# A flag for each batch: bounds of the second batch taken during attention, loads of q and k ahead of the other stores

## The edit

The bound, the flag and the general path are now one for each batch. Ahead of attention only the first batch's bounds are taken; the second batch's are taken in steps 1 to 3, its flag is written in step 11, read after step 12 (TensorE) or 13, and branched on at step 32. The rest of the split (`qk_r`) moves from `probs` to a free part of `toep`. The queue loads q and k of the first half before it stores the parts of the later chunks. v of the first half is projected and saved before the later transposes, and GpSimd adds its bias between the splits. Two of three warm-up groups ahead of the flag are gone. Bodies of the general path are left out below.

```diff
 SCATTER = {5: [(0, 0, 8), (0, 8, 9)], 6: [(0, 9, 12)], 7: [(0, 12, 15)], 8: [(0, 15, 16), (1, 0, 3)], 9: [(1, 3, 5)],
            10: [(1, 5, 8), (1, 8, 9)], 11: [(1, 9, 12)], 12: [(1, 12, 16)]}
 V_GROUP = PAIRS
+BOUND_STEPS = {1: [(2, 0)], 2: [(2, 1)], 3: [(3, 0), (3, 1)]}
+FLAG_STEP = GROUPS + PAIRS - 1
 BIAS_STEPS = 13, 14
 RING = 4
...
         tanh_g = room[:, at:at + 2 * DFF].rearrange("p (r d) -> p r d", r=2)
         gated = sb("gated", [P, 2, DFF])
-        qk_r = probs[:, 0:2, :].rearrange("p n (s t) -> p n s t", s=2)
+        qk_r = toep[:].rearrange("p h t -> p (h t)")[:, 2 * HG * NEAR:2 * HG * NEAR + 4 * CHUNK].rearrange(
+            "p (n s t) -> p n s t", n=2, s=2)
         const_sb = probs[0:1, 2, 0:SEQ // 2].bitcast(BF16)
...
+        sh_f = probs[0:1, 2, :], late_room[0:1, 0:SEQ]
+        sh_b = [a.bitcast(BF16).rearrange("p (r t) -> p r t", t=SEQ) for a in (
+            probs[0:1, 4:6, :].rearrange("p a t -> p (a t)"), late_room[0:1, 2 * SEQ:4 * SEQ])]
...
             store_parts(0)
             sp.wait_ge(far_ready, 2 * PARTS)
             sp.dma_start(far_dram, far).then_inc(far_stored, 16)
-            store_parts(1)
             sp.wait_ge(parts_stored[0], 32)
             sp.wait_ge(shift_stored, 16)
             load_q(0, 0)
             sp.wait_ge(far_stored, 16)
             load_k(0, 0)
+            store_parts(1)
+            store_parts(2)
             sp.wait_ge(parts_stored[1], 32)
             load_k(0, 1)
             load_q(0, 1)
-            store_parts(2)
             store_parts(3)
             sp.wait_ge(flag_ready, 1)
             fast = sp.value_load(fast_i[0:1, 0:1], min_val=0, max_val=1)
             with sp.If(fast < 1):
...
+                load_general(0)
...
+                if s == NHG * GROUPS:
+                    with sp.If(fast_late < 1):
+                        load_general(1)
                 step(s // GROUPS, s % GROUPS)
+                if s == FLAG_STEP + 2:
+                    sp.wait_ge(flag_ready, BATCH)
+                    fast_late = sp.value_load(fast_i[0:1, 1:2], min_val=0, max_val=1)
...
                 for s, done in ((0, split_q), (1, split_k)):
                     pool.wait_ge(mid_saved, 2 * n + s + 1)
                     pool.tensor_tensor(part[:, s, 2, t], qk_r[:, n % 2, s, :], part[:, s, 1, t], ALU.subtract).then_inc(done, 1)
-            split_rest(0)
-            split_rest(1)
-            split_rest(2)
-            split_rest(3)
...
+            split_rest(0)
+            pool.wait_ge(b3_ready, 1)
+            pool.tensor_tensor(b3_r[:], b123_sb[:, GV:BIASES], b3_p[:, 0, :], ALU.subtract).then_inc(b3_ready, 1)
+            pool.iota(xn_row[:].bitcast(I32)[:, :, D], pattern=[[P, TILES]], base=0, channel_multiplier=1).then_inc(ids_ready, 1)
+            link(pool.memset(free_rows[:], 0.0))
+            pool.iota(free_rows[:].bitcast(I32)[:, :, D], pattern=[[P, RING]], base=TOPK * TOK, channel_multiplier=1).then_inc(zeros_ready, 1)
+            split_rest(1)
             pool.wait_ge(ld_bv, 16)
             for n in range(HALVES):
                 add_value_bias(n)
+            split_rest(2)
+            split_rest(3)
...
+                if s == NHG * GROUPS:
+                    with pool.If(fast_late < 1):
+                        total_general(1)
...
-            for n in (0, 2):
-                save_xt(n)
-                save_xt(n + 1)
-                if n == 0:
-                    root(1)
+            save_xt(0)
+            save_xt(1)
+            root(1)
+            save_qk(0)
+            save_mid(0)
+            save_qk(1)
+            act.wait_ge(v_clear, 1)
+            for n in range(HALVES):
+                save_v(n)
+            act.wait_ge(ld_b123, 16)
+            act.activation(b3_p[:, 0, :], b123_sb[:, GV:BIASES], ACT.Copy).then_inc(b3_ready, 1)
+            act.wait_ge(rstd_ready, BATCH)
+            act.activation(std0[:], rstd[:], ACT.Exp).then_inc(std_ready, 1)
+            act.activation(before[:], before_f, ACT.Copy).then_inc(before_ready, 1)
+            save_mid(1)
+            save_xt(2)
+            save_xt(3)
+            act.wait_ge(b3_ready, 2)
+            act.activation(b3_p[:, 1, :], b3_r[:], ACT.Copy).then_inc(b3_ready, 1)
+            for n in (2, 3):
                 save_qk(n)
                 save_mid(n)
-                save_qk(n + 1)
-                save_mid(n + 1)
-            def save_v(n, bank):
-                act.wait_ge(v_ready, n + 1)
-                act.activation(v_heads[:, CT * n:CT * (n + 1), :, 0:DK], ps[:, bank, :].rearrange("p (t h d) -> p t h d", h=HEADS, d=DK),
-                               ACT.Copy).then_inc(v_saved, 1)
-            for n in range(HALVES):
-                save_v(n, n)
-            act.activation(before[:], before_f, ACT.Copy).then_inc(before_ready, 1)
-            act.wait_ge(ld_b123, 16)
-            act.activation(b3_p[:, 0, :], b123_sb[:, GV:BIASES], ACT.Copy).then_inc(b3_ready, 1)
-            act.wait_ge(b3_ready, 2)
-            act.activation(b3_p[:, 1, :], b3_r[:], ACT.Copy).then_inc(b3_ready, 1)
-            act.activation(std0[:], rstd[:], ACT.Exp).then_inc(std_ready, 1)
-            act.wait_ge(split_q, NCH)
-            act.wait_ge(split_k, NCH)
             act.wait_ge(const_stored, 16)
             act.wait_ge(far_stored, 16)
             act.wait_ge(ext_stored, 32)
...
+            def bound(n, side):
+                dve.wait_ge(qk_saved, 2 * n + side + 1)
+                return dve.tensor_reduce(absmax[:, side, n:n + 1], part[:, side, 0, n * CHUNK:(n + 1) * CHUNK], AX, ALU.max, apply_absolute_value=True)
+            def weigh_bound(b):
+                link(dve.tensor_reduce(sq2[:], absmax[:, :, b * HALVES:(b + 1) * HALVES], AX, ALU.max))
+                dve.tensor_tensor(sq2[:], sq2[:], sq2[:], ALU.mult).then_inc(bound_ready, 1)
+            def compare_bound(b):
+                sums = ps[0:HEADS, SUM_BANKS[b], SUM_COL[b]:SUM_COL[b] + 2]
+                dve.wait_ge(sum_ready, b + 1)
+                link(dve.tensor_copy(okc[:, 0:1], sums[:, 0:1]))
+                link(dve.tensor_tensor(okc[:, 2:3], sums[:, 1:2], okc[:, 0:1], ALU.mult))
+                link(dve.tensor_tensor(okc[:, 2:3], okc[:, 2:3], okc[:, 4:5], ALU.is_le))
+                dve.tensor_tensor(okc[:, 5:6], okc[:, 2:3], okc[:, 3:4], ALU.mult).then_inc(ok_ready, 1)
+            def set_flag(b):
+                dve.wait_ge(count_ready, b + 1)
+                dve.tensor_scalar(fast_i[:, b:b + 1], ps[0:1, SUM_BANKS[b], SUM_COL[b] + 8:SUM_COL[b] + 9], HEADS - 0.5, None, ALU.is_ge).then_inc(flag_ready, 1)
             dve.wait_ge(ld_bqk, 16)
-            for n in (0, 2):
-                split(n)
-                if n == 0:
-                    normalise_input(1)
-                else:
-                    largest(0)
-                    places(0)
-                split(n + 1)
-                if n == 0:
-                    bias_room()
-                bound(n)
-                last = bound(n + 1)
-                if n == 0:
-                    save_logits(0)
+            split(0)
+            normalise_input(1)
+            split(1)
+            bias_room()
+            for n in range(HALVES):
+                for side in range(2):
+                    last = bound(n, side)
             link(last)
-            link(dve.tensor_reduce(sq2[:], absmax[:], AX, ALU.max))
-            dve.tensor_tensor(sq2[:], sq2[:], sq2[:], ALU.mult).then_inc(bound_ready, 1)
-            dve.wait_ge(sum_ready, 1)
-            link(dve.tensor_copy(okc[:, 0:1], ps[0:HEADS, SUM_BANK, 0:1]))
-            link(dve.tensor_tensor(okc[:, 2:3], ps[0:HEADS, SUM_BANK, 1:2], okc[:, 0:1], ALU.mult))
-            link(dve.tensor_tensor(okc[:, 2:3], okc[:, 2:3], okc[:, 4:5], ALU.is_le))
-            dve.tensor_tensor(okc[:, 5:6], okc[:, 2:3], okc[:, 3:4], ALU.mult).then_inc(ok_ready, 1)
-            dve.wait_ge(count_ready, 1)
-            dve.tensor_scalar(fast_i[:], ps[0:1, SUM_BANK, 8:9], HEADS - 0.5, None, ALU.is_ge).then_inc(flag_ready, 1)
+            weigh_bound(0)
+            save_logits(0)
+            compare_bound(0)
+            split(2)
+            set_flag(0)
+            largest(0)
+            places(0)
+            split(3)
             def weigh():
                 dve.wait_ge(wexp_ready, 1)
...
                     step(0, g, {0: lambda: save_logits(1), 1: lambda: largest(1), 2: lambda: places(1)})
                 else:
                     step(0, g)
+                for n, side in BOUND_STEPS.get(g, []):
+                    bound(n, side)
             dve.wait_ge(ld_toep_rest, 16 * (NHG - 1))
             for s in range(GROUPS, ITERS * GROUPS):
                 it, g = s // GROUPS, s % GROUPS
+                if s == NHG * GROUPS:
+                    with dve.If(fast_late < 1):
+                        maximum_general(1)
                 step(it, g)
+                if s == FLAG_STEP - 1:
+                    weigh_bound(1)
+                    compare_bound(1)
```

(203 more changed lines are left out.)

24 lines of the change are left out of this document (5 added, 19 removed).

## What the kernel has to compute

```python
def layer(x, ...):                       # x: 2 x 1024 x 128
    xn = layernorm(x)
    q, k, v = split(xn @ W_qkv + b_qkv)  # 16 heads of 8
    scores = q @ k.T / sqrt(8) + rel_bias[clip(i - j + 128, 0, 256)]
    attn = softmax(scores) @ v
    logits = xn @ Wg.T                   # 8 experts, the best 2 of each token
    moe = sum over the best 2 of w * (silu(xn @ W1 + b1) * (xn @ W2 + b2)) @ W3 + b3
    return x + (attn @ W_out + b_out) + moe
```

## The kernel as it stood

| what | value |
|---|---|
| median of three runs | 348.38 us |
| profiled execution | 347.52 us, span 345.7 us |
| TensorE busy | 327.1 us (95%) |
| ScalarE busy | 297.4 us (86%) |
| VectorE busy | 236.4 us (68%) |
| GpSimd busy | 205.2 us (59%) |
| granted TensorE clock | 1.00 |
| a store of parts, 384 KB, issue to landing | 3.9 us |

### Its profile

How to read it: one execution, slowest core, us unless ns; L and a number is a source line. 1 busy time by engine, 2 the same in 40 slices (tenths; PEclk the granted TensorE clock), 3 DMA queues, 4 the chain that set the end, 5 groups by cost and what they waited for, 6 DMA issues and landing times.

```text
span 345.7 us, 13410 instructions
## 1 busy us (share of the span) xinstructions
PE 327.1 (95%) x5363; PEld 166.9 (48%) x5363; DVE 236.4 (68%) x655; ACT 297.4 (86%) x530; POOL 205.2 (59%) x271
## 2 busy tenths in 40 slices
PE   5888999999997999999999999999999999999995
PEld 5557423322322455555555555455555555543233
DVE  7998767686086835995389836994379835992383
ACT  1867798899896998999899998999989998999980
POOL 8446901777781476767667674477636675671920
PEclk9999999999999999999999999999999999999999
DMA  6495999741284555638465643646335634133702
GB/s 173 86 272 134 266 185 240 222 125 53 78 223 86 108 160 118 185 99 194 115 164 152 151 130 95 147 143 172 99 109 139 178 91 134 46 83 105 216 2 61
DMA packets 71594, 47.86 MB, mean 138 GB/s; under 512 B 31238, under 2 KB 65350, under 8 KB 71515
## 3 DMA queue, kind: packets, MB, share of 16 engines
q1 hardware_dynamic: 68347, 41.65, 48.1%
q0 software_dynamic: 2272, 4.69, 4.1%
q10 hardware_dynamic: 912, 0.66, 0.9%
HBM read 35.19 MB, written 11.98 MB: 136 GB/s over the span
## 4 chain that ended last, share of the span: by engine, by line
PE 57%; POOL 10%; DVE 9%; ACT 7%; SPq 6%; DMA 6%; issue 5%; ACTq 0%; POOLq 0%
PE ps L1429 20%; PE ps L1345 20%; PE ps L1373 10%; POOL xslot_dram L652 9%; ACT probs L811 5%; PE ps L1386 5%; DMA xslot_dram<-free_rows 4%; DVE ps L986 3%; DVE xn_row L874 2%; SPq L405 2%; ACT probs L815 1%; SPq L459 1%; PE ps L1407 1%; DMA xslot_dram<-xn_row,slot 1%; DVE st L852 1%
## 5 line engine op out<-in xcount | busy, mean ns | idle before, releaser
L811 ACT ACTIVATE probs<-ps 128x512 f32<-128x512 f32 x384 | 201.1, 611 | 20.3 <-DVE ps L986 15.1
L1429 PE MATMUL ps<-q_aug,k_aug 128*32 128x512 bf16 x2048 | 159.2, 381 | 5.4 <-ACT probs L815 0.8
L1345 PE MATMUL ps<-probs,v_aug 128*32 128x512 f32 x1024 | 131.9, 592 | 0.7 <-ACT probs L811 0.7
L1429 PEld LDWEIGHTS ps<-q_aug,k_aug 128*32 128x32 bf16 x2048 | 50.4, 95 | 120.0 <-ACT probs L811 79.7
L986 DVE SCALAR_TENSOR_TENSOR ps<-ps,ndelta,toep 128x256 f32<-128x256 f32 (+2 forms) x160 | 74.3, 514 | 38.4 <-PE ps L1429 37.2
L986 DVE SCALAR_TENSOR_TENSOR ps<-ps,toep 128x384 f32<-128x384 f32 (+2 forms) x160 | 64.6, 452 | 20.2 <-PE ps L1429 19.3
L815 ACT ACTIVATE probs<-ps 128x1024 f32<-128x1024 f32 x64 | 63.2, 1028 | 6.9 <-PE ps L1429 6.7
L684 POOL TENSOR_TENSOR gated<-gv_sb 128x256 f32<-128x256 f32 x39 | 28.4, 729 | 53.4 <-DVE gv_sb L1122 52.9
L658 POOL DMA_INDIRECT y_dram<-ytok,meta x39 | 39.1, 1004 | 15.1 <-DVE ytok L1133 9.6
L652 POOL DMA_INDIRECT xslot_dram<-xn_row,slot x32 | 31.2, 975 | 25.1 <-DMA xslot_dram<-free_rows 15.0
L1373 PE MATMUL ps<-room,w_ring 128*32 128x128 f32 x1248 | 40.9, 273 | 1.8 <-DVE room L1113 1.8
(11 more groups left out here) (143 smaller groups left out, 223.4 us busy)
## 6 DMA issues: line engine op xcount, KB each, us to landing
w_ring<-in_w_t SPq DMA_DIRECT2D x39, 256.0 KB, 3.5
w_ring<-in_w_t SPq DMA_DIRECT2D x39, 128.0 KB, 3.2
q_aug<-parts_dram SPq DMA_DIRECT2D x144, 32.0 KB
k_aug<-parts_dram SPq DMA_DIRECT2D x48, 96.0 KB
toep<-ext_dram SPq DMA_DIRECT2D x4, 768.0 KB, 11.7
parts_dram<-room SPq DMA_DIRECT2D x8, 384.0 KB, 3.9
xslot_dram<-free_rows SPq DMA_DIRECT2D x4, 650.0 KB, 12.5
room<-xslot_dram SPq DMA_DIRECT2D x36, 64.0 KB
```

Source lines behind the costliest of these rows:

```text
L811: act.activation(p[:, j2 * CHUNK:(j2 + 1) * CHUNK], ps[:, 2 * (h % 2) + j2, :], ACT.Exp, scale=QSCALE).then_inc(probs_ready, 1)
L1345: last = mm(ps[32 * h:32 * h + VROW, PV_BANKS[c], :], v_aug[:, b * BLOCKS + j, at:at + VROW], probs[:, (g % 2) * HG + h, j2 * CHUNK:(j2 + ...
L1429: last = mm(ps[strip:strip + 32, 2 * (h % 2) + j2, :], k_aug[:, h, j * P + strip:j * P + strip + 32], q_aug[:, h, c * CHUNK:(c + 1) * CHUN ...
```

## A guess before measuring

Bounds: the flag before first scores, then TensorE and ScalarE, and at step 16 the chain of zeros and scatters. Zeros +0.7 us, branch +0.5, queue about -0.6 sum to +0.6: 349.0 us, range 346.0 to 351.2.

## Measured

The edit cost 0.70% of the run time.

The changed kernel takes 350.09 us (median of ten runs, 348.58 to 353.07) against 347.52 us for the kernel before beside it: slower, ratio 1.0070 (95% interval 1.0049 to 1.0092). The ratios here are formed from the single executions, so they are not always the quotient of two medians.

What follows compares the result with a forecast made beforehand.

Steps and rivals of the forecast that it cites:

- slower as the likeliest of three outcomes: Whole kernel: slower by over 0.3% given 0.37, within 0.3% 0.34, faster by over 0.3% 0.29.
- the 0.6 us of its sum: Whole kernel: zeros 0.7 us later, 0.5 us for a branch, about -0.6 us for the queue, sum +0.6.
- 0.5 us for the branch: At step 32 each engine passes a new branch, put at 0.5 us.
- -0.6 us for the queue: The DMA queue starts its loads 1.6 us earlier and may drain sooner, about -0.6 us.
- step 16 follows the zeros and the scatters: At step 16, the first expert tile waits for zeros to land, then GpSimd's scatters; zeros 0.7 us later are passed on.
- an earlier start of attention ends in waits: Scores start 2.0 us earlier; what is left of that lead by step 12 ends in the wait at step 16.
- the issue of the zeros: In the DMA queue, zeros start near 40.3 us, 0.7 us later than 39.6.
- the landing of the second chunk's parts: In the queue, the second half's loads are held until this store has landed, about 32.4 us.
- The start of attention: First scores near 33.4 us, 2.0 us earlier, held by the second half's splits on VectorE until about 32.0.
- The 2 us that the moved bounds and the second flag were to give back: By step 12, moved bounds and TensorE's reading of the second flag give back some 2 us of the earlier start.

## Review

### Why the prediction was right in direction and too small in size

The main cause of the slowdown: the DMA queue ran late through its large transfers. The zeros that have to lie in the expert slots before GpSimd may scatter tokens landed at 62.0 us instead of 58.7, so the 32 scatters, and with them the first expert tile at step 16 (the first step that needs scattered tokens), came 3.0 us later (113.67 against 110.65), and from there to the last tile the delay only went from 3.02 to 3.04 us. Two runs show it from both sides. With two of the four zero stores moved far ahead in the changed kernel, the first scatter returned to 59.15 us and the time to that of the kernel before (348.55 us, ratio 1.0005, 0.9975 to 1.0036). With a 768 KB table put ahead of the zeros in the kernel before, the first scatter came at 64.16 us and the time was 352.77 us (ratio 1.0155, 1.0097 to 1.0212).

The late zeros have a second effect beside them from the same queue. The k of attention step 8 stands behind the zeros and the bias tables; TensorE stood 5.0 us for it, ran at the lower clock after it, and was ready for step 16 at 112.86 us, only 0.81 us before the tokens. By these rows, had the tokens come in time, 2.2 us of the 3.0 would have stayed (112.86 - 110.65). With the later bias tables out of the queue this wait went and the time did not fall (350.62 us), so late zeros are enough by themselves. Whether the wait at step 8 would be enough too, no run shows: the one that won the time back took away both.

- The forecast was 349.0 us, range 346.0 to 351.2, with slower as the likeliest of three outcomes, by a little (0.37 against 0.34 and 0.29); measured were 350.09 us. The range held; a median 2.57 us above the kernel before (350.09 - 347.52) is more than the 0.6 us of its sum. That the sum stayed small is partly luck: its 0.5 us for the branch and its -0.6 us for the queue were both wrong and nearly cancelled, so that the direction hung on the zeros alone.
- That step 16 follows the zeros and the scatters, and that an earlier start of attention ends in waits, was right. With the later bias tables out of the way TensorE reached step 16 2.1 us ahead of the kernel before and stood there 5.1 us. In the changed kernel itself the early start ended at step 8 instead, which the prediction did not foresee: TensorE reached step 16 4.0 us later than before (112.86 against 108.87).
- The term that was mis-sized is the issue of the zeros. The prediction put it at 40.3 us, +0.7; it was 42.47, +2.85. It can be added up: the second half's loads began at 31.67 instead of 29.44 us (+2.23, since they stand behind a store that waits for the third chunk's split, 2.17 us later than before); from there to the last of them 7.63 us instead of 4.90 (+2.73, nine q loads alone 5.29 us instead of 3.05); from there to the zeros 3.17 us instead of 5.28 (-2.11, two store instructions instead of four, 0.94 us instead of 2.77, and 0.3 us less for reading the flag). The prediction let the loads wait for another thing, the landing of the second chunk's parts, near 32.4 us, and from there to the zeros it left 7.9 us, where 10.8 were needed: the slower issue of the loads is what it had not counted.
- That the queue, having begun 1.6 us earlier, would drain sooner (-0.6 us) was wrong in sign: from first issue to landing the zeros took 19.55 us instead of 19.1. The queue began its loads even 2.6 us earlier (21.65 instead of 24.21), but the DMA engines moved only 42 to 91 GB/s from 36 to 40 us.
- The 0.5 us for the branch at step 32 was too much: from the first tile to the last the delay grew by 0.02 us.
- The start of attention, put near 33.4 us because the second half's splits stand ahead of it on VectorE, came at 32.08, while VectorE was still at the last split (31.49 to 32.90): they did not hold it. The 2 us that the moved bounds and the second flag were to give back were too many: in the run with the later tables out, scores began 35.44 - 32.35 = 3.1 us early and TensorE was 2.1 us early at step 16.

What stays open: why putting back the old order of the queue didn't bring the time back (351.53 us). The zeros were then issued at 40.53 us, 0.9 us behind the kernel before (0.7 of it stood already at the store of the second chunk's parts, 23.31 against 22.60), but landed 2.4 us behind it; why they took 20.6 us from issue to landing, and 22.0 us when put ahead of the flag, where 19.1 had done, no run here settles. So the late queue is shown to be the cause, with the zeros in it enough by themselves; which part of the change makes the zeros land late is known only as far as the issue times go. Open too is what share the clock has: in the profile of the changed kernel it fell to 0.50 between 26 and 28 us already, in that of the kernel before it stayed at 1.00 to the last projection.

### What to carry to other kernels

Where two chains meet at a step, starting the shorter one earlier buys only a wait; find what the later chain hangs on (here 2.6 MB of zeros in one queue) and ask of every reordering of that queue when its last transfer lands. Price a transfer by issue to landing under the load that will be there, not by its place in the program. Look for stores that wait for compute ahead of loads that are ready: here one held the second half's loads 2.2 us longer than before, though with the old order put back the time did not fall.

### What the hardware showed that was not expected

- Nine q loads of 32 KB took 3.05 us to issue in the kernel before, and 5.29 us in the changed one, beside the first steps of attention and with the DMA engines at a share of 0.15 to 0.51; with the old queue order, begun 1.1 us ahead of the first scores and not 1.6 us behind them, 3.07 us. Busy transfer engines don't explain it; the cause is open.
- In the changed kernel the last zero store had been issued at 42.47 + 7.33 = 49.80 us and the zeros landed at 62.02. The Trainium skill (Perfetto Trace Analysis, DMA Instruction — HWDGE (DVE, Sync)) says that the profiled window of an issue leaves the movement of the data out; the trace agrees, with 12.2 us between the two.
- A stop of TensorE has a price behind it. With the later bias tables out of the queue TensorE stood 5.1 us at step 16, and the granted clock behind it was 0.50, the lower of the two levels (1.2 GHz): 32 matmuls of an expert tile took 1.94 us instead of 1.08, and the second tile followed after 6.70 us instead of 5.19. Here the wait cost more than its own length.
